# First attention with turned scores three steps behind, stand-in matmuls in its first steps, and the mixture's second group of weights set apart partly on VectorE and ScalarE

**Profiler page.** The page is one execution under the profiler, slowest core; times in us unless marked ns, Lnnn a source line. Parts: engine busy times, 40 slices in busy tenths (PEclk is TensorE's granted clock), DMA queues, the critical chain, the costliest instruction groups (busy, mean ns, idle before and its releaser), DMA issues.

```text
span 462.4 us, 10889 instructions
## 1 busy us (share of the span) xinstructions
PE 398.5 (86%) x3668; PEld 311.8 (67%) x3668; DVE 254.9 (55%) x1068; ACT 177.1 (38%) x546; POOL 144.6 (31%) x328
## 2 busy tenths in 40 slices
PE   0677898889888774999999999979899999998795
PEld 0444465555555444989999988857667777776585
DVE  2154888888888633122224537825436677765243
ACT  1234555555655321223224422000134545543164
POOL 0235575675675520000002042040003333333220
PEclk9976999999999899899999999879979999998599
DMA  8310000000064103344444420000000000000011
GB/s 290 133 71 9 7 13 8 8 14 7 8 170 136 47 7 101 106 138 138 138 136 139 138 69 1 1 0 1 1 0 2 2 0 2 2 1 1 1 35 57
DMA packets 18887, 24.73 MB, mean 53 GB/s; under 512 B 3059, under 2 KB 10387, under 8 KB 18707
## 3 DMA queue, kind: packets, MB, share of 16 engines
q1 hardware_dynamic: 17682, 22.88, 15.5%
q10 hardware_dynamic: 1152, 1.18, 0.8%
HBM read 23.01 MB, written 1.05 MB: 52 GB/s over the span
## 4 chain that ended last, share of the span: by engine, by line
PE 38%; issue 10%; POOL 6%; DMA 2%; ACT 1%; SPq 1%; DVE 1%; ACTq 0%; POOLq 0%; DVEq 0%
PE ps L552 11%; PE ps L613 8%; PE ps L559 5%; PE ps L1182 3%; POOL rs L944 3%; DMA ewo<-in_ewo 2%; POOL qk L937 2%; PE ps L600 2%; PE ps L1175 1%; PE ps L959 1%; PE ps L974 1%; PE ps L582 1%; PE ps L1191 1%; PE ps L609 1%; SPq L518 1%
## 5 line engine op out<-in xcount | busy, mean ns | idle before, releaser
L378 DVE CUSTOM_DVE_ANT_0 nsh<-causal,ps 128x128 f32<-128x128 f32 x256 | 55.6, 281 | 17.7 <-PE ps L203 17.7
L740 DVE TENSOR_TENSOR hid<-gel,ps 128x512 f32<-128x512 f32 x32 | 22.0, 687 | 63.3 <-ACT gel L673 63.3
L181 POOL TENSOR_SCALAR_AFFINE_SELECT pth<-pth 128x512 f32<-128x512 f32 x64 | 39.3, 639 | 38.6 <-ACT pth L313 38.6
L313 ACT ACTIVATE pth<-ps 128x512 f32<-128x512 f32 x64 | 34.5, 590 | 30.9 <-PE ps L208 30.9
L673 ACT ACTIVATE gel<-ps 128x512 f32<-128x512 f32 x32 | 19.1, 597 | 65.4 <-PE ps L552 65.4
L203 PE MATMUL ps<-kbd,qkr 32*128 32x512 f32 x128 | 39.8, 698 | 0.9 <-ACT identb L352 0.6
L552 PE MATMUL ps<-xx,ewi 128*128 128x128 f32 x256 | 33.5, 287 | 5.5 <-DMA ewo<-in_ewo 5.5
L208 PE MATMUL ps<-qbd,qkr 32*128 32x512 f32 x128 | 37.1, 657 | 0.0
L937 POOL TENSOR_TENSOR qk<-rtm 128x256 f32<-128x256 f32 x16 | 11.6, 727 | 79.4 <-DVE rtm L1103 79.4
L613 PE MATMUL ps<-we,sc 128*128 128x128 f32 x256 | 36.3, 300 | 0.0
L552 PEld LDWEIGHTS ps<-xx,ewi 128*128 128x128 f32 x256 | 31.5, 200 | 6.5 <-DMA ewo<-in_ewo 6.4
(11 more groups left out here) (183 smaller groups left out, 884.6 us busy)
## 6 DMA issues: line engine op xcount, KB each, us to landing
ewi<-in_ewi SPq DMA_DIRECT2D x32, 256.0 KB, 2.9
ewo<-in_ewo SPq DMA_DIRECT2D x16, 256.0 KB, 3.4
mk<-in_masks SPq DMA_DIRECT2D x16, 64.5 KB, 1.9
vs<-in_v SPq DMA_DIRECT2D x16, 64.0 KB, 1.9
xx<-in_x SPq DMA_DIRECT2D x1, 1024.0 KB, 11.2
out_dram<-fin SPq DMA_DIRECT2D x8, 128.0 KB, 1.8
xx<-in_xt SPq DMA_DIRECT2D x1, 768.0 KB, 7.5
kt<-in_kt SPq DMA_DIRECT2D x1, 768.0 KB, 9.0
```

Of the source, the lines that this page charges most:

```text
L181: pool.affine_select(part, part, pattern=[[0, HQ], [1, P]], compare_op=ALU.is_ge, fill=0.0, base=0, channel_multiplier=-1).then_inc(a_se, 1)
L313: act.activation(pth[:, m % 2, HQ * g:HQ * (g + 1), :], bank[5 + g % 2].rearrange("p (j q) -> p j q", j=HQ), ACT.Exp, scale=-1.0).then_inc ...
L378: ins = dve.tensor_tensor_reduce(nsh[:, g % 2, j, :], causal[:, :], bank[3 + g % 2][:, j * P:(j + 1) * P], 1.0, -3 * NEG, ALU.add, ALU.min ...
L740: dve.tensor_tensor(hid[:, t % 2, w, :], gel[:, w, :], bank[2 * w + 1], ALU.mult).then_inc(b_hid[w], 1)
```

**Timings so far.**

| what | value |
|---|---|
| median of 3 runs | 462.7 us (461.98 to 463.01) |
| profiled execution, its span | 464.12 us, 462.4 us |
| busy, share of the span | TensorE 86%, VectorE 55%, ScalarE 38%, GpSimd 31% |
| TensorE busy, 10 to 20 us and 30 to 40 us | 5.37 and 7.23 of 10 us |
| TensorE and VectorE busy, 80 to 100 us | 17.72 and 17.23 of 20 us |
| starts of the projections (L245) of two neighbouring batches in the middle | 105.32 and 113.93 us |
| TensorE's waits on `pn` (L270), 0 to 150 us | 13.5 us in 16 waits |
| first attention ends, next block's first matmul | about 177 us, 177.88 us |
| mixture (experts of 16 batches) | 275 to 332 us |

**Reference program.**

```python
x = x + attn16(cond(x, side, embed[stage]))   # 16 batches of 128x128; both changed stages are here
x = x + ffn_mix(cond2(x, type))
x = x + retention(cond(x)); x = x + quantized_ffn(cond2(x))
# cond: softmax((x + bias) @ side.T) @ side
# attn16: 16 heads of 8, rotary on q and k, causal softmax(q k / sqrt(8)) @ v, @ Wo
# cond2: shared and per-type gated FFN, blended by a softmax over two weights that come
#        from row 0 of each batch
# ffn_mix: softmax gate over 8 experts, top 2 kept and renormalised,
#          y[b,s] = sum_e gate[e] * (x @ We[e].T + be[e])
```

**Change tried.** In the first attention the turned scores, the exponentials and everything behind them move one step later, so the pipeline has one step more (t = -2 to B+4). Three buffers get one more part each. The scores of the cond softmax for batch t+2 are issued at the end of step t, no longer for batch t+1 in the middle. VectorE's maximum and ScalarE's exponential of it move to the head of their step. The two small operations that split the maxima move from VectorE to GpSimd. TensorE gets stand-in matmuls (`turn_over`) on a zero tile into bank 7: 12 at the start, and seven in each step up to t = 3. In the mixture half of the second group's scaling by the shared weight moves to ScalarE, and block 2 of `gbd` from GpSimd to VectorE; the logits and the combination of the second group are split over two steps and their routing comes a step later. The spreading for batch 8 is issued after the experts of batch 7.

```diff
-        for t in range(-1, B + 2):
+        def maxima_parts(e):                      # GpSimd
+            ge(pool, a_hm, 4 * (e + 1))
+            ge(pool, a_mt, e - 1)
...
+            pool.tensor_copy(parts[:, :, 0:HQ], exact).then_inc(a_hi, 1)
+            ge(pool, a_hi, e + 1)
+            pool.tensor_tensor(parts[:, :, HQ:2 * HQ], exact, parts[:, :, 0:HQ], ALU.subtract).then_inc(a_lo, 1)
...
+        def turn_over(n):                         # TensorE
+
+            for _ in range(n):
+                pe.matmul(bank[7], still[:, 0:P], still[:, :], start=True, stop=True)
+
+        pe.wait_ge(a_still, 1)
+        turn_over(12)
         pe.wait_ge(s_in[0], 32)
...
-        for t in range(-1, B + 4):
-            c, h, m, o, u = t, t - 1, t - 2, t - 3, t - 4
+        for t in range(-2, B + 5):
+            c, h, e, m, o, u = t, t - 1, t - 2, t - 3, t - 4, t - 5
...
-            if is_in(c + 1):
-                if c + 1 == FIRST:
-                    pe.wait_ge(s_in[1], 32)
-                ge(pe, a_qt, c + 2)
-                ge(pe, a_yt, c + 1)
-                pe.matmul(bank[0][:, 0:P], qts[:, (c + 1) % 2, :], kt[:, c + 1, :], start=True, stop=True).then_inc(a_s, 1)
...
             if is_in(c + 1):
+                if c <= 3:
+                    turn_over(3)
                 ge(pe, a_pn, c + 2)
...                                                # turn_over(1) ahead of the matmul of pts, turn_over(3) behind it
             if is_in(o):
                 by_columns(P, o, lambda g, j: heads1[:, j, :]).then_inc(a_dn, 1)
-            if is_in(h):
-                ge(pe, a_he, 4 * h)
-                bounds(h, 2)
+            if is_in(c + 2):
...
+                ge(pe, a_qt, c + 3)
+                ge(pe, a_yt, c + 2)
+                pe.matmul(bank[0][:, 0:P], qts[:, c % 2, :], kt[:, c + 2, :], start=True, stop=True).then_inc(a_s, 1)
+            if is_in(e):
+                ge(pe, a_he, 4 * e)
+                bounds(e, 2)
...
-        for t in range(-1, B + 4):                 # VectorE
-            c, h, u = t, t - 1, t - 4
+        for t in range(-1, B + 5):
+            c, h, u = t, t - 1, t - 5
+            if is_in(c + 1):
+                q = (c + 1) % 2
+                ge(dve, a_s, c + 2)
+                ge(dve, a_exp, c)
+                dve.tensor_reduce(nmc[:, q:q + 1], bank[0][:, 0:P], AX, ALU.max, negate=True).then_inc(a_max, 1)
             if is_in(u):
                 ge(dve, a_dn, u + 1)
                 dve.reciprocal(rdn[:, :], bank[7][:, P:2 * P]).then_inc(a_rd, 1)
...
         for t in range(B):                         # mixture, TensorE
-            if t + 1 < B:
+            if t + 1 < B and t + 1 != SPLIT:
                 spread_weights(t + 1)
             experts(t)
+            if t + 1 == SPLIT:
+                spread_weights(t + 1)
...
+        def apart_by_expert(i):                    # mixture, VectorE, i = 2
+            dve.wait_ge(c_gt, i + 1)
+            for e in range(NE):
+                ins = dve.tensor_scalar(gbd[:, i, e, :], gst[:, i, :], load["own8"][:, e:e + 1], None, ALU.mult)
+            ins.then_inc(c_bd2, 1)
```

More of the change, by code:

```diff
@@ L97, in layer0_attention @@
     rtmp = sb("rtmp", [P, 4, P])
-    qkr = sb("qkr", [P, 3, 2, P])
+    qkr = sb("qkr", [P, 4, 2, P])
     kbd = sb("kbd", [P, 2, HQ, P])
-    qbd = sb("qbd0", [P, 3, HQ, P])
-    vz = sb("vz", [P, 4, H0, 32])
+    qbd = sb("qbd0", [P, 4, HQ, P])
+    vz = sb("vz", [P, 5, H0, 32])
     nsh = sb("nsh", [P, 2, HQ, P])
@@ L108, in layer0_attention @@
     aot = sb("aot", [P, P])
+    still = sb("still", [P, 512], BF16)
     s_idx, s_ident, s_x, s_emb, s_wqk, s_wvo, s_rope0, s_own, s_causal = (sem(n) for n in (
@@ L113, in layer0_attention @@
     s_vs = [sem("s_vs0"), sem("s_vs1")]
+    a_still = sem("a_still")
     (a_zero, a_bits, a_qt, a_s, a_max, a_exp, a_rec, a_pn, a_ptp, a_pt, a_ytp, a_yt, a_qk, a_vp, a_v, a_rt, a_rope,
@@ L166, in apart_by_head @@
             for j in range(HQ):
-                ins = pool.tensor_scalar(kbd[:, c % 2, j, :], qkr[:, c % 3, 1, :], own[:, 0, j:j + 1], 1.0, ALU.mult, ALU.mult)
+                ins = pool.tensor_scalar(kbd[:, c % 2, j, :], qkr[:, c % 4, 1, :], own[:, 0, j:j + 1], 1.0, ALU.mult, ALU.mult)
             ins.then_inc(a_kbd, 1)
         def apart_queries(c):
-            ge(pool, a_st, 4 * (c - 2))
+            ge(pool, a_st, 4 * (c - 3))
             for j in range(HQ):
-                ins = pool.tensor_scalar(qbd[:, c % 3, j, :], qkr[:, c % 3, 0, :], own[:, 0, j:j + 1], 1.0, ALU.mult, ALU.mult)
+                ins = pool.tensor_scalar(qbd[:, c % 4, j, :], qkr[:, c % 4, 0, :], own[:, 0, j:j + 1], 1.0, ALU.mult, ALU.mult)
             ins.then_inc(a_qbd, 1)
@@ L182, in below @@
                                channel_multiplier=-1).then_inc(a_se, 1)
-        for t in range(-1, B + 2):
-            if is_in(t + 1):
-                query(t + 1)
-            if is_in(t - 2):
-                below(t - 2, 0)
-                below(t - 2, 1)
+        def maxima_parts(e):
+            ge(pool, a_hm, 4 * (e + 1))
+            ge(pool, a_mt, e - 1)
+            parts = mx[:, e % 2, :].rearrange("p (g r) -> p g r", g=4)
+            exact = nmh[:, e % 2, :].rearrange("p (g j) -> p g j", g=4)
+            pool.tensor_copy(parts[:, :, 0:HQ], exact).then_inc(a_hi, 1)
+            ge(pool, a_hi, e + 1)
+            pool.tensor_tensor(parts[:, :, HQ:2 * HQ], exact, parts[:, :, 0:HQ], ALU.subtract).then_inc(a_lo, 1)
+        for t in range(-2, B + 3):
+            if t == 2:
+                pool.wait_ge(a_zero, ZEROS)
+            if is_in(t - 2):
+                maxima_parts(t - 2)
+            if is_in(t + 2):
+                query(t + 2)
+            if is_in(t - 3):
+                below(t - 3, 0)
+                below(t - 3, 1)
             if is_in(t):
                 apart_by_head(t)
-            if is_in(t - 2):
-                below(t - 2, 2)
-                below(t - 2, 3)
+            if is_in(t - 3):
+                below(t - 3, 2)
+                below(t - 3, 3)
             if is_in(t):
@@ L199, in _ @@
     def _(pe):
+        def turn_over(n):
[3 more added lines that the diff above has]
+        turn_over(12)
         pe.wait_ge(s_in[0], 32)
         def scores(h, g):
-            pe.matmul(bank[3 + g % 2], qkr[32 * g:32 * g + 32, h % 3, 0, :], kbd[32 * g:32 * g + 32, h % 2, :, :],
+            pe.matmul(bank[3 + g % 2], qkr[32 * g:32 * g + 32, h % 4, 0, :], kbd[32 * g:32 * g + 32, h % 2, :, :],
                       start=True, stop=True).then_inc(a_hs, 1)
         def turned(m, g):
-            pe.matmul(bank[5 + g % 2], qkr[32 * g:32 * g + 32, m % 3, 1, :], qbd[32 * g:32 * g + 32, m % 3, :, :],
+            pe.matmul(bank[5 + g % 2], qkr[32 * g:32 * g + 32, m % 4, 1, :], qbd[32 * g:32 * g + 32, m % 4, :, :],
                       start=False, stop=True).then_inc(a_st, 1)
@@ L241, in _ @@
                 ge(pe, a_yt, c + 1)
-                ge(pe, a_nb, c - 1)
+                ge(pe, a_nb, c - 2)
                 ge(pe, a_rt, c)
@@ L246, in _ @@
                 ins.then_inc(a_qk, 1)
-                ge(pe, a_x, c - 4)
+                ge(pe, a_x, c - 5)
                 ge(pe, a_v, c)
                 pe.matmul(bank[1][:, 2 * P:3 * P], yts[:, c % 2, :], wv[:, :], start=True, stop=True).then_inc(a_vp, 1)
-            if is_in(c + 1):
-                if c + 1 == FIRST:
-                    pe.wait_ge(s_in[1], 32)
-                ge(pe, a_qt, c + 2)
-                ge(pe, a_yt, c + 1)
-                pe.matmul(bank[0][:, 0:P], qts[:, (c + 1) % 2, :], kt[:, c + 1, :], start=True, stop=True).then_inc(a_s, 1)
             if is_in(m):
@@ L274, in _ @@
                 ge(pe, a_aot, o)
-                by_columns(0, o, lambda g, j: vz[:, o % 4, HQ * g + j, :]).then_inc(a_pv, 1)
+                by_columns(0, o, lambda g, j: vz[:, o % 5, HQ * g + j, :]).then_inc(a_pv, 1)
             if is_in(c + 1):
+                if c <= 3:
+                    turn_over(1)
                 ge(pe, a_pt, c + 2)
@@ L285, in _ @@
                 pe.matmul(bank[1][:, P:2 * P], wo[:, :], aot[:, :], start=True, stop=True).then_inc(a_ow, 1)
-            if is_in(h):
-                ge(pe, a_lo, h + 1)
+            if is_in(e):
+                ge(pe, a_lo, e + 1)
                 ge(pe, a_rt, min(c + 1, B))
-                pe.transpose(bank[2][:, 0:P // 2].bitcast(BF16), mx[:, h % 2, :], identb[:, :]).then_inc(a_mt, 1)
+                pe.transpose(bank[2][:, 0:P // 2].bitcast(BF16), mx[:, e % 2, :], identb[:, :]).then_inc(a_mt, 1)
             if is_in(o):
                 by_columns(P, o, lambda g, j: heads1[:, j, :]).then_inc(a_dn, 1)
-            if is_in(h):
-                ge(pe, a_he, 4 * h)
-                bounds(h, 2)
+            if is_in(c + 2):
+                if c + 2 == FIRST:
+                    pe.wait_ge(s_in[1], 32)
+                ge(pe, a_qt, c + 3)
+                ge(pe, a_yt, c + 2)
```

(102 more changed lines are left out.)

**Predicted.** TensorE was taken to bound both places, by waits and a halved clock as much as by work. Terms -9 - 2.5 + 5 - 4.5 = -11 us gave 451.7 us, range 443 to 459 us.

**After the run.** New time over old: 0.9685, so faster.

The changed kernel takes 448.71 us (median of 4 runs, 446.4 to 449.2), the kernel before took 462.86 us beside it. The ratio is 0.9685, with a 95% interval of 0.9648 to 0.9723: 14.2 us less. The profiled execution took 448.46 us, with a span of 446.8 us. In what follows, an execution that took over 1.5% more than the fastest of its kernel is left out of medians and ratios and given beside them.

What follows compares the result with a forecast made beforehand.

Steps and rivals of the forecast that it cites:

- the four places of gain or loss: First five attention batches -9 us, ten middle steps -2.5, drain +5, mixture -4.5; sum -11 us.
- one statement about the mechanism: Middle attention steps: the two splits of the maxima leave VectorE off the end of the step and gain nothing more.
- the term for the drain: End of the attention: one drain step more, about 7 us of mostly latency, less some waits lost; costs about 5 us.
- The early batches: First five attention batches: stand-ins fill waits and raise the clock, early cond scores remove the pn wait; 9 us saved.
- The middle steps: Attention: the 0.68 us wait before pn's turn goes, head maxima come about 0.4 us later; 0.25 us for each of ten steps.
- the new wait that VectorE's order brings at the second pair of scores: Middle steps: cond maximum before the reciprocal delays head maxima by about 0.4 us; the second pair of scores waits for them.
- The mixture: Wait for gbd shrinks from 3.44 to about 0.9 us, slow experts behind it return to two microseconds; 4.5 us together.
- The way to the other side: Clock stays low early, stand-ins cost 7 us, middle steps no faster, longer drain paid in full: about 466 us; slower 0.09.

**Why the prediction was right about the time, and where its steps missed.**

Forecast were 451.7 us and a gain of 11 us; measured were 448.71 us and 14.2 us. The time lies in the range given. The direction and three of the four places of gain or loss were read rightly; one statement about the mechanism was wrong, several terms were too small, and the term for the drain agrees with the changed kernel's trace partly by luck.

**Main cause.** No single part makes the 14 us. The largest is TensorE's speed at the start of the attention, where five batches went from 48.6 to 35.9 us. With nothing but stand-in matmuls added to the old kernel they take 40.6 us, because the same eight projection matmuls fell from 2.08 to 1.16 us already in the second batch, and that kernel took 457.91 us against 463.89, 6.0 us less (2.6 to 7.9 by its interval). Taken out of the changed kernel one at a time, the mixture's part costs 6.0 us (454.66 us) and the extra pipeline step 3.1 us (451.79 us). What the stand-ins are worth in the changed kernel as a whole is not settled: without them two executions took 449.5 and 449.8 us, 1 us more than the changed kernel, and two 456.5 and 457.2. In the trace of one of the first two, batch 5 starts 4.0 us later than in the changed kernel.

**The early batches: mechanism right, size off.** The forecast was that stand-ins fill waits and bring full speed earlier, and that the cond scores issued ahead take the wait on pn away: 9 us. 12.7 us were measured, of which 2.1 us went back because batch 0 started later (15.60 instead of 13.50 us); about 1 us of that is the later start of the first matmul on loaded data (10.06 instead of 9.01 us). On the old order of work stand-ins alone saved 8.1 us of the five batches; without them the changed kernel took 41.5 us, at 2.08 us per eight projections in batches 1 to 3. The part not counted was the extra step. With it undone the five batches took 40.3 us, 4.3 us more, as more work lies between the same marks: 128 matmuls of the mixture of values against 64, and 28 of the turned scores against 20. That work is paid later, in the drain. The cond scores issued ahead, which were also credited here, add next to nothing without the extra step: 40.6 us with stand-ins alone, 40.3 us with the scores ahead too. With the extra step in place, the maximum of these scores at the head of the step matters: put back to the middle, the five batches took 37.8 us, 1.9 us more.

The full speed is the upper of TensorE's two levels, 2.4 GHz, and the early one 1.2 GHz; the granted clock is 1.00 from 20 to 40 us in the changed kernel and 0.51 and 0.50 in the same stretches with only the opening stand-ins. The Trainium skill, "TensorE: Matmul & The Clock Gate", section "What's actually happening", says that "the default state is throttled, and activity releases the throttle". The traces agree in part: with stand-ins in the early waits (9.16 of 10 us busy between 10 and 20 us, against 5.37 before) the eight projections are at 1.16 us from the second batch. But with only the opening stand-ins TensorE was recorded busy for 9.18 and 9.11 of 10 us between 20 and 40 us and stayed at the lower level.

**The middle steps: read in the right place, but one effect denied that exists.** 0.25 us per step were forecast, 0.43 us measured (8.62 to 8.19), 4.3 us for ten steps instead of 2.5. Right were the vanished wait of 0.68 us on pn and the new wait that VectorE's order brings at the second pair of scores: 0.42 us in the trace, as estimated. With the maximum put back into the middle of the step, the 0.42 us went, the 0.68 us came back and the step took 8.47 us: it is the place at the head, and not the early scores by themselves, that takes the wait on pn away. Wrong was the statement that taking the split of the maxima off the end of VectorE's step gains nothing. With the extra step undone and the split back there, TensorE waited 0.35 us for it and the step took 8.73 us, more than in the kernel before. The split did not show while TensorE waited for pn; when that wait went, it became the next limit. Whether the later maxima of VectorE's new order have a part in its lateness was not tested. The wait of 0.31 us on nmbd in the middle steps also went and was not in the sum: the cond scores now lie in it.

**The drain: right in direction, its size partly luck.** 5 us were forecast for one step more, and 5.5 us measured in the changed kernel's trace (28.4 to 33.8 us). Three variants with the same drain (without stand-ins, with the opening ones alone, with the old mixture) took 36.4 to 36.6 us, 8.1 to 8.2 us more than before. What differs is how long TensorE is at half speed: about 4 us in the changed kernel's trace, about 13 us in theirs. With the cond maximum in the middle of the step there was no half speed in the drain, and it took 32.2 us. The same 32 matmuls show it, first in the changed kernel, with two marks of neighbouring steps, then with the old mixture:

```profile
144.59 1.70 PE L243 MATMUL ps<-pth,vz 128*32 128x128 f32 x32
148.31 0.39 PE L237 MATMUL ps<-nmbd,minus 32*128 32x512 bf16 x2 [0.31 <-ACT nmbd L388]
151.90 1.08 PE L243 MATMUL ps<-pth,vz 128*32 128x128 f32 x32
155.00 0.39 PE L237 MATMUL ps<-nmbd,minus 32*128 32x512 bf16 x2 [0.31 <-ACT nmbd L388]
```

```profile
149.86 1.94 PE L243 MATMUL ps<-pth,vz 128*32 128x128 f32 x32
...
158.64 1.94 PE L243 MATMUL ps<-pth,vz 128*32 128x128 f32 x32
```

The forecast took about 7 us for a step of the drain from two rows that are 7.8 us apart; at full speed a step takes 6.7 us (148.31 to 155.00). Of the nearly 10 us that the extra step gives in the first five batches and the ten middle ones, 3.2 us are given back here in the changed kernel's trace and up to 5.9 us in the other three, against 30.6 us with the step undone.

**The mixture: right, a little small.** 4.5 us were forecast, 5.6 measured. The wait for gbd, the weights set apart by expert, went from 3.44 to 0.20 us, where 0.9 was expected. Three batches of experts were slow in the kernel before, and none is now. They took 3.07, 2.79 and 3.78 us instead of 2.05, 3.5 us too much together, and the first of them lay ahead of the wait:

```profile
291.16 3.07 PE L613 MATMUL ps<-we,sc 128*128 128x128 f32 x16
...
304.50 2.79 PE L613 MATMUL ps<-we,sc 128*128 128x128 f32 x16
```

With the old mixture put back alone, the wait of 3.43 us and two batches of half-speed experts came back and the kernel took 454.66 us. In the old kernel with stand-ins the same wait was followed by only 1.2 us of lost speed, in one batch. The changed kernel waits 1.24 us for the split weights, but that is no price of the new mixture: with the old one put back TensorE waited 1.25 us for them. Two things make the wait short: TensorE runs batch 7's experts while gbd is set apart, and VectorE does in 1.54 us what GpSimd does in 2.86 us. Their shares were not separated.

**The way to the other side.** The forecast put it at about 466 us if the clock stayed low, the stand-ins cost 7 us, the middle steps gained nothing and the longer drain was paid in full. With its own 5 us for the drain and 4.5 us for the mixture these terms add up to about 470 us (462.7 + 7 + 5 - 4.5). No variant came near.

**What stays open.** The spread between executions of one kernel (449.5 to 457.2 us without stand-ins) is as large as some of the differences between kernels. The traces show three places where it can arise: waits for expert weights (2.0 to 5.9 us in total), spells of half speed in the drain, and how much slow work follows the wait for gbd. None was isolated. The parts therefore rest on the stages of single traces first, on the medians second, and the intervals of several variants overlap. The attention with only the opening stand-ins was traced in one execution, which took 459.03 us where the other three took 448.3 to 454.2.

**What to carry to other kernels.**

When the first steps of a pipeline run the same matmuls at half the later speed, cheap matmuls on a constant tile in the waits of those steps buy the speed back; those ahead of the first data alone did not in the one execution that was traced. When a wait is removed, look at what it was hiding: here the next chain was 0.35 us behind it, and only a step more of lag, paid for once in the drain, turned the freed time into a gain. A long wait of TensorE costs more than itself, as the work behind it may run slowly: 3.4 us of waiting was followed by 1.2, 2.5 and 3.5 us of lost speed in three traces. And one trace is one draw: before a stage of it is credited to a change, look at the same stage in other traces that share its code, as here the drain of 33.8 against 36.5 us.

**What the runs showed of the hardware.**

TensorE was busy and slow at once for a long time. With the opening stand-ins alone it was busy for 9.18 and 9.11 of 10 us between 20 and 40 us and still at a granted clock of 0.51 and 0.50; the first projections at full speed were those of batch 5, at 59.29 us. Twelve stand-ins back to back took 5.07 us in the changed kernel, which is 0.42 us for each 512 columns, half speed to the end, and the first real pair after 3.7 us of idle time still took 0.77 us. This is not the same in every execution: with the old mixture behind the same start the twelve took 4.16 us, so the last of them ran faster, and the first real pair still took 0.77 us after 3.4 us of idle time; with the opening ones alone they took 5.30 us, and the pair took 0.52 us after 3.2 us. Inside the steps of the changed kernel, from batch 0 on, three of them took 0.81 us.

The record of the granted clock can miss this. The rows below give, for ten microseconds each of the changed kernel without stand-ins, the busy time of TensorE, its weight loads, VectorE, ScalarE and GpSimd, then the granted clock, the DMA share and GB/s. The first says 1.00 while the eight projections at 22.07 us take 2.08 us; durations of equal matmuls are the safer gauge.

```profile
20.00:30.00 10.00, 9.18 (x26) 4.90 (x27) 5.28 (x37) 2.03 (x11) 4.29 (x13) 1.00 0.33 117
30.00:40.00 10.00, 8.74 (x35) 4.03 (x31) 5.13 (x37) 2.94 (x16) 3.61 (x11) 0.93 0.04 11
```

The Trainium skill, "TensorE: Matmul & The Clock Gate", section "Seeing it yourself", warns that such events are "observed to be unreliable"; this case agrees.

The start of real work moves by itself: the first matmul on loaded data began between 8.8 and 10.1 us in the eight traces, with no order by kernel, so the first microsecond of a difference in the early batches is not the change's.
